# Feed-forward columns in three parts of two chunks, the last tile's rounding, turns and down products part by part

**Profile.** The page is one execution under the profiler, slowest core; times in us unless marked ns, Lnnn a source line. Parts: engine busy times, 40 slices in busy tenths (PEclk is TensorE's granted clock), DMA queues, the critical chain, the costliest instruction groups (busy, mean ns, idle before and its releaser), DMA issues.

```text
span 278.2 us, 6385 instructions; the slowest of 8 cores (274.8 to 278.2 us)
## 1 busy us (share of the span) xinstructions
PE 231.5 (83%) x2078; PEld 132.4 (48%) x2078; DVE 180.4 (65%) x432; ACT 152.9 (55%) x274; POOL 95.8 (34%) x118
## 2 busy tenths in 40 slices
PE   7895895998787786998997899998888896898782
PEld 7563353553232324555452544443364474666561
DVE  0599866259999879889513323047766587878852
ACT  2175377254767646688786267878555622552220
POOL 3089899133556614255822000010140104043100
PEclk9999799599999979999999799999999999999998
DMA  5997090000000000000000000000000000000010
GB/s 129 297 330 249 19 263 35 2 0 2 0 2 0 2 2 2 2 2 1 4 2 0 0 2 4 0 2 0 4 0 1 2 1 0 2 0 0 20 38 22
DMA packets 4896, 10.07 MB, mean 36 GB/s; under 512 B 448, under 2 KB 2560, under 8 KB 4736
## 3 DMA queue, kind: packets, MB, share of 16 engines
q1 hardware_dynamic: 4592, 9.40, 11.1%
q10 hardware_dynamic: 272, 0.26, 0.5%
HBM read 9.14 MB, written 0.52 MB: 35 GB/s over the span
## 4 chain that ended last, share of the span: by engine, by line
PE 46%; DVE 17%; issue 15%; ACT 9%; POOL 7%; DMA 3%; SPq 1%; DVEq 1%; ACTq 0%; POOLq 0%
PE PS L648 15%; PE PS L710 10%; PE PS L858 7%; ACT probs L958 5%; PE PS L879 4%; DMA xb<-in_xb 3%; POOL small L1417 2%; DVE SB L1172 2%; PE PS L539 2%; PE PS L805 2%; DVE taken L1164 2%; PE PS L596 2%; DVE ARENA L222 2%; PE PS L785 1%; PE PS L831 1%
## 5 line engine op out<-in xcount | busy, mean ns | idle before, releaser
L958 ACT ACTIVATE probs<-PS 128x1024 f32<-128x1024 f32 (+1 forms) x104 | 97.4, 988 | 49.9 <-PE PS L648 49.7
L710 PE MATMUL PS<-probs,vals 128*32 128x512 f32 (+3 forms) x496 | 57.7, 552 | 7.8 <-DVE taken L1164 3.1
L240 POOL TENSOR_TENSOR ARENA<-ARENA 128x528 f32<-128x528 f32 (+2 forms) x14 | 18.3, 1310 | 49.3 <-DVE ARENA L232 47.9
L539 PE MATMUL PS<-averages 128*128 128x128 f32 x162 | 25.4, 304 | 2.4 <-POOL eps L1395 1.4
L539 PEld LDWEIGHTS PS<-averages 128*128 128x128 f32 x162 | 23.3, 216 | 4.7 <-issue 3.5
L858 PE MATMUL PS<-wgu,ARENA 128*128 128x352 f32 x64 | 20.9, 467 | 4.7 <-DVE ARENA L1339 4.1
L648 PE MATMUL PS<-q,kpast 32*128 32x256 f32 (+1 forms) x384 | 23.0, 360 | 1.8 <-ACT probs L958 1.5
L710 PEld LDWEIGHTS PS<-probs,vals 128*32 128x32 f32 (+1 forms) x496 | 11.0, 108 | 26.9 <-issue 24.8
L648 PEld LDWEIGHTS PS<-q,kpast 32*128 32x128 f32 x384 | 16.0, 184 | 12.0 <-issue 11.9
L648 PE MATMUL PS<-qsel,kpast 32*128 32x256 f32 (+1 forms) x288 | 17.3, 360 | 4.2 <-ACT probs L958 4.1
L648 PEld LDWEIGHTS PS<-qsel,kpast 32*128 32x128 f32 x288 | 12.1, 184 | 14.5 <-issue 14.3
(11 more groups left out here) (152 smaller groups left out, 404.6 us busy)
## 6 DMA issues: line engine op xcount, KB each, us to landing
ARENA<-in_xkT SPq DMA_DIRECT2D x3, 512.0 KB, 11.1
ARENA<-in_xk SPq DMA_DIRECT2D x3, 512.0 KB, 12.3
ARENA<-in_w_gu SPq DMA_DIRECT2D x1, 1408.0 KB, 8.6
ARENA<-in_w_dn SPq DMA_DIRECT2D x1, 704.0 KB, 10.1
xb<-in_xb SPq DMA_DIRECT2D x1, 640.0 KB, 7.8
ARENA<-in_xbT SPq DMA_DIRECT2D x1, 512.0 KB, 8.8
out<-xb SPq DMA_DIRECT2D x4, 128.0 KB, 1.7
w<-in_l_wqkv SPq DMA_DIRECT2D x1, 384.0 KB, 10.6
```

The lines of the kernel that those rows point to most:

```text
L240: return eng.tensor_tensor(x, m, x, ALU.subtract)
L539: pe.matmul(PS[:, bank, 0:P], averages[:], averages[:], start=True, stop=True)
L710: return pe.matmul(dst, lhs, rhs, start=start, stop=stop, skip_group_check=True)
L958: act.activation(probs[:, n % PBUFS, 2 * side:2 * side + 2, 0:w], PS[:, b:b + 2, 0:w], ACT.Exp, scale=SCALE).then_inc(exp_done, 1)
```

**Timings so far.**

| what | value |
|---|---|
| time before | 280.45 us, median of 3 runs (280.23 to 280.61) |
| profiled execution | 279.75 us, span of its slowest core 278.2 us |
| spans of the 8 cores | 274.8 to 278.2 us |
| busy in the span | PE 231.5 (83%), VectorE (DVE) 180.4 (65%), ScalarE (ACT) 152.9 (55%), GpSimd (POOL) 95.8 (34%) |
| granted TensorE clock of the slowest core | 0.966 of full speed |
| chain that ended last | PE 46%, VectorE 17%, issue 15%, ScalarE 9%, GpSimd 7% |
| 200 to 220 us | PE 17.4 of 20 us busy, VectorE 13.1, ScalarE 11.7, GpSimd 4.8 |
| 220 to 240 us | PE 15.9, VectorE 14.9, ScalarE 7.2, GpSimd 3.3 |
| 240 to 260 us | PE 16.4, VectorE 16.1, ScalarE 7.9, GpSimd 6.1 |
| from 260 us | PE 11.4 of the last 18, VectorE 9.0, ScalarE 3.7 |

**Reference program.**

```python
# D = 256, H = 16 query heads of 16, KVH = 4, S = 2048, B = 2, F = 704, WIN = 64
x = hidden
x = x + layernorm(attn(layernorm(x)))          # a global layer, then a local one (window 64), each x + attention(rmsnorm(x))
x = x + layernorm(ffn(layernorm(x)))

def fp4_quant_dequant(x):                      # along the last dimension, in blocks of 16
    scale = max(max(abs(xb)) / 6.0, 1e-12)
    xn = xb / scale
    idx = searchsorted([0.25, 0.75, 1.25, 1.75, 2.5, 3.5, 5.0], abs(xn))
    return [0, .5, 1, 1.5, 2, 3, 4, 6][idx] * sign(xn) * scale

def fp4_linear(x, w):
    return einsum('bsk,nk->bsn', fp4_quant_dequant(x), fp4_quant_dequant(w))

def ffn(x):
    h = silu(fp4_linear(x, w_gate)) * fp4_linear(x, w_up)    # 704 columns each
    return fp4_linear(h, w_down)
```

**Modification.**

- The 704 gate and up columns are taken in three parts of 256, 256 and 192 columns (two chunks of 128, the last chunk 64) instead of four quarters of 176. Tiles 0 and 1 so make six gate_up steps through bank 7, not eight; tiles 2 and 3 make six steps in banks 4, 5, 4 and 2, 3, 0, where they made four of two quarters. The gate and up rows of the weights are laid out to match.
- The second turns go in three steps of two chunks for every tile instead of two steps of four and two chunks.
- The last tile's seven rounding steps and its two dequantising steps are made once for each part, on that part's columns alone. The down products of tiles 2 and 3 are issued in three pieces, each after its part's copies. Tile 2's down product goes to bank 7 instead of 4, tile 3's to bank 1 instead of 0, and tile 2's first piece waits for tile 1's output.
- A tile's gate step waits only for the turned weights of its own part, and its first down product for all of them.
- The list SHARED has a new order: two weight turns come before the first output projections of the global layer, and six of them now come behind the gate_up steps of tiles 0 and 1, between their second turns. PLAN and BUSY have new numbers from the first attention steps on, so that the order of issue differs on every engine. The BUSY list has 25 entries (69 matmuls) where it had 18 (57).

```diff
 GROUPS = [(8, 4), (12, 2), (0, 4), (4, 4)]
 
 FC = [(c, min(P, F - c)) for c in range(0, F, P)]
-QUARTER = F // 4
+
+THIRDS = [slice(c, min(c + 2 * P, F)) for c in range(0, F, 2 * P)]
+NTH = len(THIRDS)
 WT = 2 * F // P
 PRED = 1.0 - 2.0 ** -24
 FFW = WT * D + DC * F
@@ PLAN: the order of the steps, of which these lines are the core @@
...
-    weight_turn=(143.19, 146.66, 150.23, 154.53, 158.33, 160.2, 178.52, 181.25, 184.64, 186.84, 188.26, 189.55),
-    turn_z=(191.55, 192.97, 207.47, 228.12),
-    gate_up=(194.07, 197.66, 201.24, 205.67, 209.33, 213.3, 217.91, 221.5, 222.74, 229.01, 231.41, 233.82),
-    round_h=(210.67, 211.68, 213.24, 214.37, 216.17, 217.85, 219.26, 225.76, 228.93, 229.19, 229.8, 230.82, 231.71, 232.59,
-        234.88, 237.08, 237.34, 237.95, 240.13, 241.02, 241.91, 242.83, 244.38, 244.64, 246.12, 247.14, 248.02, 249.43),
-    dequantise_h=(220.27, 233.61, 242.91),
...
-    down=(240.35, 245.7, 250.71, 256.04),
-    y=(245.15, 252.36, 254.62, 259.85),
-    dequantise_hv=(250.43,),
-    busy=(141.179, 189.049, 197.659, 201.239, 203.239, 209.329, 210.769, 213.299, 217.909, 221.499, 227.609, 229.009, 237.129,
-        238.939, 240.349, 245.699, 250.709, 256.039),
...
+    weight_turn=(82.58, 85.81, 119.28, 140.38, 144.47, 167.42, 213.94, 217.07, 218.94, 221.18, 223.42, 225.95),
+    turn_z=(175.78, 195.64, 206.36, 226.92),
+    gate_up=(179.39, 184.8, 189.88, 198.62, 204.6, 209.11, 210.44, 212.2, 215.74, 228.06, 230.3, 232.53),
+    round_h=(196.99, 198.23, 198.83, 199.78, 201.06, 202.21, 205.31, 213.68, 215.66, 216.34, 217.29, 218.51, 219.6, 220.83,
+        224.9, 226.82, 227.22, 227.83, 228.85, 229.74, 230.63, 232.71, 233.27, 233.67, 235.03, 235.57, 236.86, 237.91, 238.35,
+        239.78, 241.04, 241.44, 241.98, 242.45, 242.91, 244.04, 246.36, 246.76, 247.16, 247.63, 248.03, 248.44),
+    dequantise_h=(206.33, 221.85, 231.62),
...
+    down=(234.36, 240.64, 246.42, 247.34, 248.22, 248.92, 250.33, 251.25),
+    dequantise_hv=(238.81, 244.43, 248.89),
+    y=(240.08, 245.39, 251.74, 254.09),
+    busy=(187.559, 189.879, 194.069, 198.619, 200.949, 206.359, 207.789, 209.109, 210.439, 212.199, 215.739, 220.059, 224.539,
+        228.059, 229.799, 230.299, 232.529, 234.359, 236.799, 237.899, 239.879, 245.489, 246.419, 248.219, 250.329),
-
-GATES = [(i, [q], [7]) for i in range(2) for q in range(4)] + [(2, [0, 1], [4, 5]), (2, [2, 3], [4, 5]), (3, [0, 1], [0, 1]), (3, [2, 3], [2, 3])]
-
-
-def gates(i):
-
-    return sum(tile <= i for tile, _, _ in GATES)
+def third(n):
+
+    return n // NTH, n % NTH, THIRDS[n % NTH]
+
+
+
+ROUNDS = [(i, [0, 1, 2]) for i in range(FN - 1)] + [(FN - 1, [t]) for t in range(NTH)]
+
+
+def rounds(i):
+
+    return sum(tile <= i for tile, _ in ROUNDS)
+
+
+def round_columns(p):
+    return slice(THIRDS[ROUNDS[p][1][0]].start, THIRDS[ROUNDS[p][1][-1]].stop)
+
+
+
+DOWNS = [(0, [0, 1, 2]), (1, [0, 1, 2])] + [(i, [t]) for i in (2, 3) for t in range(NTH)]
+
+
+def downs(i):
+
+    return sum(tile <= i for tile, _ in DOWNS)
@@ -316,16 +337,18 @@
 
 
 
-SHARED = ([("kv", 0), ("kv", 1), ("turn_past", 0), ("kv", 2), ("turn_past", 1), ("kv", 3), ("turn_past", 2), ("turn_past", 3)]
-          + [("wo", 0), ("wo", 1), ("turn_x1", 0), ("turn_x1", 1), ("qkv2", 0), ("qkv2", 1), ("turn2", 0), ("turn2", 1)]
-          + [("wo", 2), ("turn_x1", 2), ("qkv2", 2), ("turn2", 2)] + turns(0, 1, 2, 3, 4, 5)
-          + [("wo", 3), ("turn_x1", 3), ("qkv2", 3), ("output", 0), ("output", 1), ("turn2", 3)] + turns(6, 7, 8, 9, 10, 11)
-          + [("turn_z", 0), ("turn_z", 1)] + [("gate_up", m) for m in range(8)] + [("turn_h", n) for n in range(4)] + [("down", 0), ("down", 1)])
-
-
-
-BUSY = [(4, 15), (3, 19), (2, 19), (2, 19), (2, 19), (3, 20), (2, 20), (4, 20), (5, 20), (4, 20), (4, 20), (2, 20), (3, 20), (2, 20),
-        (2, 20), (6, 20), (3, 20), (4, 20)]
+SHARED = [("kv", 0), ("kv", 1), ("turn_past", 0), ("turn_past", 1), ("kv", 2), ("kv", 3), ("turn_past", 2), ("turn_past", 3),
+          ("weight_turn", 0), ("weight_turn", 1), ("wo", 0), ("wo", 1), ("turn_x1", 0), ("turn_x1", 1), ("qkv2", 0), ("qkv2", 1),
+          ("weight_turn", 2), ("wo", 2), ("turn_x1", 2), ("qkv2", 2), ("turn2", 0), ("turn2", 1), ("turn2", 2), ("weight_turn", 3),
+          ("weight_turn", 4), ("wo", 3), ("turn_x1", 3), ("output", 0), ("qkv2", 3), ("output", 1), ("weight_turn", 5), ("turn2", 3),
+          ("turn_z", 0), ("gate_up", 0), ("gate_up", 1), ("gate_up", 2), ("turn_z", 1), ("gate_up", 3), ("gate_up", 4), ("gate_up", 5),
+          ("weight_turn", 6), ("weight_turn", 7), ("weight_turn", 8), ("turn_h", 0), ("weight_turn", 9), ("turn_h", 1),
+          ("weight_turn", 10), ("turn_h", 2), ("weight_turn", 11), ("turn_h", 3), ("turn_h", 4), ("turn_h", 5), ("down", 0), ("down", 1)]
+
+
+
+BUSY = [(3, 19), (2, 19), (8, 19), (2, 19), (2, 19), (2, 20), (4, 20), (2, 20), (2, 20), (2, 20), (2, 20), (2, 20), (2, 20), (2, 20),
+        (2, 20), (2, 20), (2, 20), (2, 20), (2, 20), (2, 20), (6, 20), (8, 20), (2, 20), (2, 20), (2, 20)]
 
 
...
-        O_BANK, Z_BANK, DOWN_BANK = (7, 7, 5, 0), (7, 7, 5, 1), (7, 7, 4, 0)
-        TH_BANKS = ((7, 7), (7, 7), (4, 5), (2, 3))
+        O_BANK, Z_BANK, DOWN_BANK = (7, 7, 5, 0), (7, 7, 5, 1), (7, 7, 7, 1)
+        GU_BANK, TH_BANK = (7,) * 6 + (4, 5, 4) + (2, 3, 0), (7,) * 6 + (5, 4, 5) + (2, 3, 0)
...
@@ -842,40 +871,58 @@
                 last.then_inc(f["zT_mm"], 1)
 
             def gate_up(m):
-                i, quarters, banks = GATES[m]
+                i, t_, cols = third(m)
                 pe.wait_ge(f["zT_out"], i + 1)
                 if i < 2:
-                    pe.wait_ge(wturn_out, len(WEIGHT_TURNS))
+                    pe.wait_ge(wturn_out, DC * (t_ + 1))
                     shared_bank("gate_up", m)
-                elif m == gates(1):
+                elif m == 2 * NTH:
                     pe.wait_ge(own2["k_out"], 2 * len(ITEMS))
-                elif m == gates(1) + 1:
-                    pe.wait_ge(f["hid_done"], m)
-                elif m == gates(2):
+                elif m == 2 * NTH + 2:
+                    pe.wait_ge(f["hid_done"], m - 1)
+                elif m == 3 * NTH + 2:
                     pe.wait_ge(f["x2_done"], 4)
-                for q, bank in zip(quarters, banks):
-                    for k in range(DC):
-                        last = pe.matmul(PS[:, bank, 0:2 * QUARTER], zT[i % 2][:, k, :], wgu[:, k, 2 * QUARTER * q:2 * QUARTER * (q + 1)],
-                                         start=(k == 0), stop=(k == DC - 1))
+                w = 2 * (cols.stop - cols.start)
+                for k in range(DC):
+                    last = pe.matmul(PS[:, GU_BANK[m], 0:w], zT[i % 2][:, k, :], wgu[:, k, 2 * cols.start:2 * cols.start + w],
+                                     start=(k == 0), stop=(k == DC - 1))
                 last.then_inc(f["gu_mm"], 1)
 
             def turn_h(n):
-                i, half_ = n // 2, n % 2
-                pe.wait_ge(f["hq_done"], i + 1)
+                i, t_, cols = third(n)
+                if i == FN - 1:
+                    pe.wait_ge(hlast_done, t_ + 1)
+                else:
+                    pe.wait_ge(f["hq_done"], i + 1)
                 if i < 2:
                     shared_bank("turn_h", n)
+                elif i == 2:
+
+                    pe.wait_ge(f["hid_done"], n + (2, 2, 1)[t_])
+                    if t_ == 2:
+                        pe.wait_ge(f["hT_out"], copied(n - 2))
                 else:
-                    pe.wait_ge(f["hid_done"], gates(i))
-                for k in range(4 * half_, min(4 * half_ + 4, len(FC))):
-                    c0, cw = FC[k]
-                    last = pe.transpose(PS[0:cw, TH_BANKS[i][half_], P * (k % 4):P * (k % 4) + P], hq[i % 2][:, c0:c0 + cw], I)
+                    pe.wait_ge(f["hid_done"], n + 1)
+                for k in range(2):
+                    c0, cw = FC[2 * t_ + k]
+                    last = pe.transpose(PS[0:cw, TH_BANK[n], P * k:P * k + P], hq[i % 2][:, c0:c0 + cw], I)
                 last.then_inc(f["hT_mm"], 1)
 
-            def down_(i):
-                pe.wait_ge(f["hT_out"], 3 * (i + 1))
+            def down_(n):
+                i, parts = DOWNS[n]
+                pe.wait_ge(f["hT_out"], copied(NTH * i + parts[-1]))
+                if n == 0:
+                    pe.wait_ge(wturn_out, len(WEIGHT_TURNS))
                 if i < 2:
-                    shared_bank("down", i)
-                for k, (f0, fw) in enumerate(FC):
+                    shared_bank("down", n)
+                elif n == downs(1):
+                    pe.wait_ge(f["y_done"], 2)
+                    pe.wait_ge(f["final_done"], 2)
+                elif n == downs(2):
+                    pe.wait_ge(f["zT_out"], FN)
+                chunks = [2 * t_ + k for t_ in parts for k in range(2)]
+                for k in chunks:
+                    f0, fw = FC[k]
```

(143 more changed lines are left out.)

155 lines of the change are left out of this document (68 added, 87 removed).

**Predicted.** The prediction took the kernel's end as bound by a chain through shared PSUM bank 7 and VectorE's fixed order of work. Terms: -3.2 - 5.0 + 3.7 = -4.5 us, so 276.0 us, range 272.0 to 279.8.

**After the run.** Faster: a run takes 1.5% less time than it did.

The kernel after the change takes 276.09 us (median of 4 runs, 275.76 to 276.43) where before took 280.34 (279.98 to 280.61): ratio 0.985, 95% interval 0.9822 to 0.9878. The forecast was 276.0 us. The profiled execution took 276.16 us, against 279.75 before; the cores' spans were 271.2 to 274.6 us.

The account below looks back on a forecast made before the run.

Parts of the forecast that it names:

- the order: Order of issue: no gain term of its own; as a risk, it could hold PE at attention and give 282.5 us.
- six rounds of bank 7 for eight: Gate and up rounds of tiles 0 and 1: about 30 us falls to 26.4 us, 3.2 us counted as gain.
- The shortest distance of two rounds: Bank 7, tiles 0 and 1: 3.75 us before; some 4.6 us for 256 columns, about 3.9 us for 192.
- this move: Six weight turns placed behind the bank 7 rounds: said to help the rounds' gain, with no size of its own.
- The end behind the last rounding: Last tile's rounding end to last addition: 10.2 us falls to about 5.2 us with only 192 columns left, gain 5.0.
- More VectorE work: Last tile's steps in three parts: longer operations and 18 more issue gaps cost about 3.7 us, VectorE nearly always busy.
- This pair of terms: Last tile in three parts: 5.0 us gained at the end against 3.7 us more VectorE work.
- The rival: PE held in-order at attention behind steps waiting for bank 7, rounds' gain lost twice over: 282.5 us; chance of slower 0.13.

**Why the time came out as predicted, and not for the reasons given.**

**The main cause.** The new order moves attention: TensorE reaches the first local scores (those of the window layer) of block 0 with their keys ready and nothing in front. The gap between two exponentials there fell from 8.8 to 3.7 us (means of 8 cores), attention ended 4.3 us earlier and the last addition came 3.3 us earlier. It is the order and not the new column parts: with the new order on the old quarters the gap was 3.7 us on all cores too, and with the parts in the old order it was 7.5 to 9.2 us. With the old stand put back into the new kernel (last fixed sum, VectorE's take of it, four constant matmuls waiting for the take, all ahead of the scores) the gap was 7.5 us again and the end came 3.7 us later on one core, 3.4 and 2.0 us on the two others that could be read. Of the 5.1 us, 3.9 are the gap at full clock, 7.5 us for 3.7. The other 1.2 are TensorE's clock: before, the granted clock fell to half in the stand on six of eight cores (gap 9.2 us, on the other two 7.5); after, it stayed full there on all.

Two things had to change together. With only the keys of the halo item (the tokens next to a block) made earlier in the old kernel the gap stayed at 9.2 us on the slowest core, and the kernel took 283.7 us, as its bursts ahead of the gap came 4.4 us later; with only the stand removed the scores waited for the keys and then ran at half clock, gap 8.7 us for 9.2. The prediction took the order as a help and a risk and gave it no term: that is one step that failed, and the sum came out right because another one fell away. That the two nearly cancel is luck.

**The step that fell away: six rounds of bank 7 for eight, forecast -3.2 us.** The prediction took the rounds for the chain that sets the end, 30 us before and 26.4 after (its own terms, twice 4.6 + 4.6 + 3.9, add up to 26.2). The shortest distance of two rounds was right: 4.65 us in a kernel with the parts in the old order, 4.6 forecast. But in the kernel after, the rounds stand 5.3 to 9.0 us apart between attention's steps, 31.8 us from the first to the last where the eight took 27.2, and they start 17 us earlier (190.4 for 207.8). And it did not reach the end: from the last exponential to the last addition the kernel takes 57.8 us, 56.9 before, and 58.8 with the last tile in one piece, which is what the order and the rounds make there without the last tile's parts: +1.9 us for -3.2. Tile 1's last round now starts 8.0 us behind the last exponential (222.2 and 214.2; before 234.9 and 218.8, 16.2 us). Then bank 7 still has to turn the six weight tiles that the new order puts there, from the fourth on in alternation with the turns of tile 0, each waiting for the last one's copy, and tile 1's first turn starts at 240.4 us; tile 3's products start at 241.7, before at about 244.5 (the last 16 of 24 passes that began at 242.1). VectorE was not the limit: it stood idle for 4.7 us, up to 246.5, until tile 3's first round had been through ScalarE. In that stretch the granted clock was also at half, from 234.0 to 244.3 us, where before had full; by the same pieces at full clock that cost about 3 us, an estimate from the chain's rows (the products 2.9 for 1.7 us, turns 0.6 to 0.7 for 0.4, the constant matmuls 0.85 for 0.45). So the work moved behind the rounds, with the clock that fell over it, took what they gave. This is read from the traces; no run moved the weight turns alone. The prediction called this move a help and gave it no price.

What two more rounds cost in this order is open. With quarters in the new order, eight rounds, the kernel took 289.7 us, and 290.7 with the fourth round moved out of attention's way; there attention ended as early as in the new kernel (213.5 us for 214.2), and tile 1's last round came 7.8 us later than with six. The places of the steps of both were fitted by hand, so the excess of 14 us is no price of two rounds, and it is not shown that eight rounds could not have done as well.

**The end behind the last rounding, forecast -5.0 us (10.2 to 5.2).** It became 7.1 us, and 5.7 us shorter than with the last tile in one piece in the same order (12.8 us). The 1.9 us above the forecast: the last turn (266.89) started 1.5 us behind the rounding's end (265.38), as two pieces of down product stood ahead of it in TensorE's program; the last eight passes, two pieces, took 2.1 us where one of 1.0 was counted; and 0.7 us came back, as the first of these pieces did not wait for the last copies. The Trainium skill's page "Perfetto Trace Analysis", section "Tensor Engine Instruction (MATMUL, LD_WEIGHTS)", grants TensorE a limited reordering of weight loads ahead of running matmuls; no turn overtook a down piece in these traces. A wait for bank 7 was hardly the reason: with tile 2's down product in another bank the end behind the rounding was 6.9 us, 0.2 us shorter.

**More VectorE work, forecast +3.7 us.** With the last tile in one piece the rounding ended 4.7 us sooner after the last exponential. The rows of the last tile's steps give 2.8 us more busy time in three parts and 0.1 us of gap before each of the 18 more steps, 4.6 us in all; the prediction had 2.6 us and 0.06 us a gap. It also said that VectorE was nearly always busy there, but before the change it was busy for 40 of the 57 us behind the last exponential. So the parts gave 5.7 and took 4.7 us; with the whole tile the kernel took 277.08 us, against 276.09, 1.0 us where 1.3 was forecast. This pair of terms was right in sign and nearly in size.

**The rival**, that the order would hold TensorE up at attention until the kernel took 282.5 us, did not come true. Hand-made mixtures of the two orders took 284 to 293 us, but only one of them clearly by this mechanism: with a round placed ahead of attention's last keys the last exponentials came at 220.2 us for 214.2. The others lost the most of it ahead of the gap or behind attention.

**What to carry to other kernels.**

In a program with a fixed order on each engine, read the longest hole in the bottleneck's stream first, and list everything that stands in the program between its two ends: here a sum, a wait for another engine and four filler matmuls made a hole of 9 us, and removing one reason alone won 0.5 us of it at most. A filler matmul that waits for a semaphore held up all that stood behind it (3.9 us here, together with the sum it waited for). When steps leave one stretch of a shared resource, look for where they went: with six weight turns behind them, six rounds made the end no shorter than eight had. And when a sum comes out right, check each term: here the largest effect, 5.1 us in the gap, had none, and the stretch that was to give 3.2 us took 1.9.
